# Half tables from seven block products instead of eight, with the sums of inputs and of weights on GpSimd

## The edit

A unit of 250 rows is seen as two by two blocks A11..A22 (125 rows by 512 inputs) and the weights as B11..B22 (512 by 512). Seven block products give the four results, as in Strassen's method with Winograd's sums: operands A11, S2, A12, S3, S1, A22, S4 meet B11, T2, B21, T3, T1, T4, B22. GpSimd makes the weights' sums T during the first two layers (to DRAM), and the inputs' sums S for every unit, from one buffer for the raw piece. Banks A, B, C hold several partial results in turn, which ScalarE and VectorE copy or add into an output ring. At a change of weights each of the seven products has its own 512 by 512 block, in two parts of 1024 columns; GpSimd makes the low part of the second. SyncE stores the results. All loops are unrolled. Lookups, fold and top layers keep their work in other places of the memory.

```diff
+X_A11, X_S2, X_A12, X_S3, X_S1, X_A22, X_S4 = range(PRODUCTS)
+W_B11, W_T2, W_B21, W_T3, W_T1, W_T4, W_B22 = range(PRODUCTS)
+BANK_OF = [BANK_A, BANK_B, BANK_A, BANK_B, BANK_C, BANK_B, BANK_C]
...
+                def load_unit(u):   # SyncE
+                    if u < UNITS:
...
+                            sp.wait_ge(operand_split, PRODUCTS * u)
...
+                        sp.dma_start(x_piece, src).then_inc(unit_landed, 16)
...
+                for u in range(UNITS):
...
+                    store(u, "C11")
+                    if changes:
+                        for i in range(6, 10):
+                            load_block(first + i)
+                    load_unit(u + 2)
+                    store(u, "C22")
...
+                def unit_sums(u):   # GpSimd
+                    pool.wait_ge(unit_landed, 16 * (u + 1))
+                    if u:
+                        pool.wait_ge(operand_split, PRODUCTS * u)
+                    pool.tensor_tensor(S3, A11, A21, ALU.subtract).then_inc(x_sums, 1)
+                    pool.tensor_tensor(S1, A21, A22, ALU.add).then_inc(x_sums, 1)
+                    pool.wait_ge(x_sums, 4 * u + 2)
+                    pool.tensor_tensor(S2, S1, A11, ALU.subtract).then_inc(x_sums, 1)
+                    pool.wait_ge(x_sums, 4 * u + 3)
+                    pool.tensor_tensor(S4, A12, S2, ALU.subtract).then_inc(x_sums, 1)
+                unit_sums(0)
+                for u in range(UNITS):
+                    s = HALF_UNITS[u].weights
+                    if u + 1 < UNITS:
+                        unit_sums(u + 1)
+                    if u == LAST_UNIT[s] and s + 1 < SETS:
+                        for o in range(PRODUCTS):
+                            weights_lo(pool, set_block(s + 1, o, 1))
...
+                def operand_hi(u, o):   # ScalarE
+                    i = PRODUCTS * u + o
+                    if i >= X_PLACES:   # 11
+                        act.wait_ge(products, i - X_PLACES + 1)
...
+                    act.activation(operand(i)[0], raw_operand[o], ACT.Copy).then_inc(operand_rounded, 1)
...
+                def u2(u):   # VectorE
+                    dve.wait_ge(first_copied, u + 1)
+                    dve.wait_ge(products, PRODUCTS * u + X_S2 + 1)
+                    wait_place(dve, u, "C12")
+                    dve.tensor_tensor(result_at(u, "C12"), bank_at(u, BANK_B), right_first(u), ALU.add).then_inc(u2_done, 1)
...
+                for u in range(UNITS):
...
+                    if u:
+                        c12(u - 1)
+                    first_biased(u)
+                    if follows:
+                        operand_lo(u + 1, 0)
+                        operand_lo(u + 1, 1)
+                    u2(u)
+                    if changes:
+                        set_weights_lo(s + 1, 0)
+                    if follows:
+                        operand_lo(u + 1, 2)
...
+                    c22(u)
+                    if changes:
+                        set_weights_lo(s + 1, 3)
+                    if follows:
+                        operand_lo(u + 1, 5)
+                        operand_lo(u + 1, 6)
+                    c21(u)
+                    if changes:
+                        for o in range(4, PRODUCTS):
+                            set_weights_lo(s + 1, o)
...
+                def half_product(u, o):   # TensorE
...
+                    pe.wait_ge(operand_split, i + 1)
...
+                    elif o == X_A12:
+                        pe.wait_ge(first_copied, u + 1)
+                    elif o == X_S3:
+                        pe.wait_ge(u2_done, u + 1)
...
+                    elif o == X_A22:
+                        pe.wait_ge(u3_done, u + 1)
+                    else:
+                        pe.wait_ge(done["C22"], u + 1)
...
+                    for kb in range(HALF_KB):
+                        op = three_passes(half_bank(u, which)[0:ROWS, :], (x_hi[:, kb, :], x_lo[:, kb, :]),
+                                          (w_hi[:, kb, :], w_lo[:, kb, :]), opens and kb == 0, kb == HALF_KB - 1, not opens)
```

More of the change, by code:

```diff
@@ L65 @@
 NCOLS = COL_WT3 + M2
[L68 to L103, removed]
+PRODUCTS = 7
@@ new lines, with __init__ @@
+class HalfUnit:
+    def __init__(self, weights, field, k, first_piece, bias):
+        self.weights, self.field, self.k, self.bias = weights, field, k, bias
+        self.made = first_piece is None
+        self.piece = (PIECES[2] if field == 3 else 0) + k if self.made else first_piece + k
+HALF_UNITS = [HalfUnit(w, f, k, first, bias) for w, f, first, bias in TABLES for k in range(PIECES[f])]
+UNITS = len(HALF_UNITS)
+FIRST_UNIT = [min(u for u in range(UNITS) if HALF_UNITS[u].weights == s) for s in range(SETS)]
@@ new lines @@
+LAST_UNIT = [max(u for u in range(UNITS) if HALF_UNITS[u].weights == s) for s in range(SETS)]
+OUT_PLACES = 5
+RESULTS = ("C11", "C21", "C12", "C22")
+PLACE, STORED_BEFORE = [], []
+_place = {"C21": 0, "B": 1, "C12": 2, "C11": 3, "C22": 4}
+_stores = [0] * OUT_PLACES
+for _u in range(UNITS):
+    PLACE.append(dict(_place))
+    STORED_BEFORE.append({r: _stores[p] for r, p in _place.items()})
+    for _r in RESULTS:
+        _stores[_place[_r]] += 1
+    _place = {"C21": _place["C11"], "B": _place["C22"], "C12": _place["C21"], "C11": _place["C12"], "C22": _place["B"]}
@@ L199, in table_path @@
[L199 to L206, removed]
+        sums_t = dram("sums_t", [SETS, 4, 2, P, H])
+        first = first_loads.slab
+        slab = Slab(nc, ctx, "slab", 6 * 4 * BLOCK + X_PLACES * BLOCK + 7 * BLOCK // 2 + OUT_PLACES * BLOCK // 2 + BLOCK)
@@ new lines, in table_path @@
+        slots = [slab.place(f"w_slot{i}", [P, 4 * H], 4 * i * BLOCK, F32R) for i in range(4)]
+        slots.append(first.place("w_slot4", [P, 4 * H], 0, F32R))
+        slots += [slab.place(f"w_slot{i}", [P, 4 * H], 4 * (i - 1) * BLOCK, F32R) for i in range(5, 7)]
+        parts = [first.place(f"w_part{i}", [P, H], i * BLOCK) for i in range(4)]
+        SLOT_OF = [4, 5, 6, 0, 1, 2, 3]
+        AT_X = 24 * BLOCK
+        AT_NEW = AT_X + X_PLACES * BLOCK
+        AT_OUT = AT_NEW + 7 * BLOCK // 2
@@ new lines, in half_weights, with x_places @@
+        def half_weights(o):
+            at = slots[SLOT_OF[o]]
+            return [at[:, i * 2 * H:(i + 1) * 2 * H].rearrange("p (k c) -> p k c", k=HALF_KB) for i in range(2)]
+        def x_places(first, last):
+            return wide(x_ring[:, first:last, :].rearrange("p a c -> p (a c)"))
+        not_x = [[wide(slots[5][:]), wide(slots[6][:])], [x_places(3, 7), x_places(7, 11)]]
+        fold_x = [[x_places(5, 7), x_places(7, 9)], [x_places(0, 2), x_places(2, 4)]]
+        top_low = first.place("top_low", [P, 4 * H], 4 * BLOCK, F32R)
@@ new lines, in table_path, with operand @@
+        top_x = [[wide(slots[3][:]), wide(top_low[:])], [x_places(0, 4), x_places(5, 9)]]
+        z_hi, z_lo = wide(slots[4][:]), wide(slots[5][:])
+        folded = [[wide(slots[6][:]), wide(slots[0][:])], [wide(slots[1][:]), wide(slots[2][:])]]
+        def operand(i):
+            at = x_ring[:, i % X_PLACES, :]
+            return [at[:, part * N1:part * N1 + HALF_KB * ROWS].rearrange("p (k c) -> p k c", k=HALF_KB) for part in range(2)]
+        x_piece = wide(x_new[:, 0:KB * COLS])
+        x_made = [x_new[:, KB * COLS + i * HALF_KB * ROWS:KB * COLS + (i + 1) * HALF_KB * ROWS]
+                  .rearrange("p (k c) -> p k c", k=HALF_KB) for i in range(3)]
@@ L236, in table_path @@
[L236 to L257, removed]
+        def half_bank(u, which):
+            return bank[(0 if u % 2 else 4) + which]
+        x_first_landed, w_landed = first_loads.x_landed, first_loads.w_landed
@@ new lines, in table_path @@
+        parts_landed = sem("parts_landed")
+        sums_made = sem("sums_made")
+        sums_stored = sem("sums_stored")
+        unit_landed = sem("unit_landed")
+        x_sums = sem("x_sums")
+        operand_rounded = sem("operand_rounded")
+        operand_split = sem("operand_split")
+        products = sem("products")
+        first_copied = sem("first_copied")
+        done = {r: sem(f"{r}_done") for r in RESULTS}
+        u2_done, u3_done = sem("u2_done"), sem("u3_done")
+        half_stored = [sem(f"half_stored{i}") for i in range(OUT_PLACES)]
@@ new lines, in load_unit @@
+                def load_unit(u):
+                    if u < UNITS:
+                        sp.wait_ge(x_split, 2 * NOT_PIECES)
+                        if u:
+                            sp.wait_ge(operand_split, PRODUCTS * u)
+                        src = t["x_pieces"][HALF_UNITS[u].piece]
+                        if HALF_UNITS[u].made:
+                            src = tanh_t[HALF_UNITS[u].piece]
+                            for ring in range(4):
+                                sp.wait_ge(not_stored[ring], 16 * NOT_GROUPS // 4)
+                        sp.dma_start(x_piece, src).then_inc(unit_landed, 16)
+                    elif u < UNITS + FOLD_UNITS:
+                        sp.wait_ge(operand_split, PRODUCTS * UNITS)
```

(277 more changed lines are left out.)

600 lines of the change are left out of this document (309 added, 291 removed).

## The program it belongs to

```python
# per row: e[f] = tbl_f[ids[:, f]], f = 0..7, width 1024, batch 2048
t2, t3 = tanh(relu(e[2, 3] @ Wn1 + bn1) @ Wn2 + bn2)        # "not" fields
and_out = sum over pairs (0,1), (2,3): relu(v0 @ Wa1[:1024] + v1 @ Wa1[1024:] + ba1) @ Wa2 + ba2
or_out  = relu(e4 @ Wo1[:1024] + e5 @ Wo1[1024:] + bo1) @ Wo2 + bo2
z = (and_out + or_out + e6 + e7) / 5
y = relu(relu([z, dense] @ W_top1 + b_top1) @ W_top2 + b_top2) @ W_top3
```

## Where the time went without the edit

| | |
|---|---|
| median of 3 runs | 1557.29 us (1548.76 to 1559.11) |
| span of the profiled execution | 1559.9 us |
| TensorE busy | 1526.6 us (98%) |
| VectorE busy | 467.4 us (30%) |
| ScalarE busy | 273.0 us (17%) |
| GpSimd busy | 174.2 us (11%) |

### Its profile

One profiled execution on the slowest core, in us unless ns is written; L12 is line 12 of the kernel. 1 busy time (PEld: TensorE's weight loads), 2 busy tenths in 40 slices (PEclk: granted clock), 3 DMA queues, 4 the chain that ended last, 5 costly groups with the idle time before them and its releaser, 6 DMA issues.

```text
span 1559.9 us, 16328 instructions
## 1 busy us (share of the span) xinstructions
PE 1526.6 (98%) x6764; PEld 1229.7 (79%) x6764; DVE 467.4 (30%) x443; ACT 273.0 (17%) x405; POOL 174.2 (11%) x146
## 2 busy tenths in 40 slices
PE   6999999999999999999999999999999899999998
PEld 5888888888887777777777777777887777787775
DVE  4311122111122231142222331101345544435350
ACT  3111131111221131131111221111112221222121
POOL 0000000000000000000000023200004434435330
PEclk9999999999999999999999999999999999999999
DMA  7422144222243253263222352423216656647440
GB/s 286 159 100 77 69 136 169 104 101 98 76 176 99 72 199 107 73 220 99 99 99 72 109 210 98 131 96 100 94 70 212 202 185 192 203 147 245 137 161 2
DMA packets 72666, 206.09 MB, mean 132 GB/s; under 512 B 6536, under 2 KB 27144, under 8 KB 71584
## 3 DMA queue, kind: packets, MB, share of 16 engines
q1 hardware_dynamic: 16760, 86.86, 16.0%
q0 software_dynamic: 18432, 67.12, 13.5%
q10 hardware_dynamic: 37416, 51.32, 10.0%
HBM read 155.09 MB, written 50.18 MB: 132 GB/s over the span
## 4 chain that ended last, share of the span: by engine, by line
PE 94%; DMA 2%; DVE 2%; POOL 1%; issue 1%; ACT 0%; SPq 0%; POOLq 0%; ACTq 0%; DVEq 0%
PE bank L809 30%; PE bank L811 30%; PE bank L810 30%; PE bank L893 3%; DMA stage<-half,ids_now 2%; PE bank L928 1%; POOL stage L423 1%; DVE stage L748 1%; PE bank L938 0%; DMA stage<-x_pieces_in 0%; DMA stage<-w_blocks_in 0%; DVE stage L757 0%; PE bank L867 0%; PE bank L909 0%; DVE x_lo L771 0%
## 5 line engine op out<-in xcount | busy, mean ns | idle before, releaser
L809 PE MATMUL bank<-x_hi,w_hi 128*128 128x500 f32 (+2 forms) x904 | 356.3, 394 | 13.1 <-DVE w_lo L333 13.1
L809 PE MATMUL bank<-w_hi,x_hi 128*125 128x512 f32 x928 | 365.6, 394 | 0.3 <-DVE w_lo L333 0.3
L810 PE MATMUL bank<-w_lo,x_hi 128*125 128x512 f32 x928 | 365.2, 394 | 0.0
L811 PE MATMUL bank<-w_hi,x_lo 128*125 128x512 f32 x928 | 365.1, 393 | 0.0
L811 PE MATMUL bank<-x_hi,w_lo 128*128 128x500 f32 (+2 forms) x904 | 352.9, 390 | 0.0
L810 PE MATMUL bank<-x_lo,w_hi 128*128 128x500 f32 (+2 forms) x904 | 352.7, 390 | 0.0
L635 DVE CAST x_hi<-stage 128x2000 fp32r<-128x2000 f32 (+1 forms) x57 | 69.3, 1217 | 501.0 <-PE bank L811 482.2
L809 PEld LDWEIGHTS bank<-x_hi,w_hi 128*128 128x128 f32 x904 | 172.6, 191 | 47.3 <-issue 13.6
L809 PEld LDWEIGHTS bank<-w_hi,x_hi 128*125 128x125 f32 x928 | 171.7, 185 | 44.4 <-issue 0.7
L811 PEld LDWEIGHTS bank<-w_hi,x_lo 128*125 128x125 f32 x928 | 171.7, 185 | 43.9
L810 PEld LDWEIGHTS bank<-w_lo,x_hi 128*125 128x125 f32 x928 | 172.2, 186 | 42.9
(11 more groups left out here) (63 smaller groups left out, 864.5 us busy)
## 6 DMA issues: line engine op xcount, KB each, us to landing
stage<-x_pieces_in SPq DMA_DIRECT2D x29, 1000.0 KB, 5.5
half<-small ACTq DMA_DIRECT2D x116, 250.0 KB
stage<-w_blocks_in SPq DMA_DIRECT2D x52, 512.0 KB, 4.3
hidden_t<-small ACTq DMA_DIRECT2D x40, 250.0 KB
stage<-hidden_t SPq DMA_DIRECT2D x10, 1000.0 KB, 5.2
tanh_t<-small ACTq DMA_DIRECT2D x40, 250.0 KB
stage<-tanh_t SPq DMA_DIRECT2D x10, 1000.0 KB, 4.8
stage<-fold_pieces_in SPq DMA_DIRECT2D x8, 1024.0 KB, 4.8
```

What stands on the lines that cost most here:

```text
L809: pe.matmul(out, s_hi, m_hi, start=start, stop=False)
L810: pe.matmul(out, s_hi, m_lo, start=False, stop=False)
L811: return pe.matmul(out, s_lo, m_hi, start=False, stop=stop)
```

## Timing with the edit

New time over old: 1.0223, so slower.

The changed kernel takes 1590.22 us (median of 4 runs, 1582.82 to 1594.26) against 1557.58 us before: ratio 1.0223, 95% interval 1.0181 to 1.0264, 32.6 us slower.

A forecast was written before the change was run, and what follows sets the result against it. TensorE was taken to bound the half-table stage. Its 565 us plus 33, 3 x 18 and 10 gave 662 us for 646, and with a few us for the clock 1580 us in all, range 1540 to 1612.

The forecast's parts named there:

- TensorE's own saving: Half-table stage: 84 matmuls per unit in place of 96 save 2.8 us, 81 us in all, if TensorE never waits.
- A ring in every unit: Half-table stage: load, GpSimd's sums and u2 form a loop of 20.8 us per unit, 1.3 above TensorE's; 33 us in all.
- GpSimd's sum of 500 columns: Each of GpSimd's three input sums per unit was estimated at 1.85 us, 5.5 us for three.
- Three changes, 18 us each: At each change of weights GpSimd subtracts blocks before its sums, so u2 comes 13 to 20 us late; 3 x 18 us.
- GpSimd's seven subtractions: At each change of weights GpSimd subtracts seven blocks, 25.6 us, ahead of the next sums.
- The first unit waits some 10 us for the second piece: Start of the half-table stage: a wait of some 10 us for the second input piece.
- A few us for the clock: Half-table stage: a few us more where TensorE's clock falls in the waits.

## Looking back

### Why the prediction was right, and which terms were off

The main cause of the measured time is what happens at the three changes of weights. With them left out the kernel took 1515.4 us, 75 us less than the changed kernel and 2.9% under the kernel before. Seven products in place of eight take 81 us of work from TensorE at the full clock. Against that stand, by the run without changes, 75 us for the changes, 19 us of other waits in the stage (10 of them in the first unit), 13 us that TensorE was busy beyond 565 even there, and 7 us behind the stage: about 114, and so 33 us slower.

- *TensorE's own saving, 2.8 us per unit, 81 us.* Right: in quiet stretches 86 matmuls fill 20 us, 0.23 us each, with no idle time.
- *A ring in every unit, 20.8 us against TensorE's 19.5, 33 us in all: the next piece lands, GpSimd makes three sums, and only then comes u2, VectorE's addition that TensorE's fourth product waits for.* Such waits were there, the size was off. With no changes of weights the waits for u2 were 12.8 us in the whole stage, 7.0 of them in the first unit, so the ring cost some 6 us. The mis-sized term was GpSimd's sum of 500 columns: 1.13, 1.45 and 1.26 us, 3.8 for three, not 5.5; with it, and the load at 5.7 us, the ring's sum is 19.5 us, level with TensorE. It had been scaled from a row of 1024 columns at 3.65 us; here 1024 columns took 2.72 us on the mean. The Trainium skill, GPSIMD Engine Reference, section 3.1, measures 4497 ns for a two-input add of 2048 fp32 columns. Scaled, that is an estimate of 1.1 us for 500; in this trace the first sum agrees with 1.13 us, and the other two took longer, 1.45 and 1.26.
- *Three changes, 18 us each, since GpSimd subtracts seven blocks ahead of its next sums and u2 comes late.* The place was right, the size too small (75 us for three, with the clock, against 54), and the step named was not the main one. The longest wait of each change was for the 0.58 us copy of the first product, which frees the bank that the third product goes on in. ScalarE (VectorE in sets with a bias) ran its program in order and had the last blocks of weights ahead of that copy. Moving the weights of the last two products behind it took 26 us off (1564.0).
- Those blocks were late in good part because SyncE issued them behind the next piece of 1 MB, for which it had waited 5.9 us until VectorE had split the old one. At the first change the last two blocks landed 11.4 us after their issue, and 5.6 with the piece issued behind them. Issuing the piece last took 18 to 22 us off (1568.0); cutting ten of the fourteen loads to 8 of 1024 columns, with the order kept, took 2 (1588.5): the waits for the copy fell from 42 to 28 us together, and other waits grew.
- *GpSimd's seven subtractions.* They cost 19 us, with VectorE making all fourteen instead (1571.0). The waits that shrank were those for u2 (19.2 to 9.6 us) and u3, its like for the sixth product (9.6 to 3.9), and VectorE's subtraction of 1024 columns of weights fell from 1.73 us on the mean beside GpSimd to 1.22. These causes overlap: order and GpSimd's part together gave 1553.5, 37 us, not 45.
- *The first unit waits some 10 us for the second piece.* Right: 2.8 us for the first copy and 6.9 for u2.
- *A few us for the clock.* Too small. TensorE was busy 590.5 us of the stage where its matmuls at 0.232 us make 565. With no changes it was 578.0, so the changes make 12.5 us of that; the other 13, at a granted clock of 0.99, the runs do not split. Behind the 14.2 us wait the granted clock was 0.59 over 20 us, part of it at 1.2 in place of 2.4 GHz. That stretch held 26 matmuls in 10.28 us busy, 0.40 us each in place of 0.23.
- *Not forecast:* the stages behind the half tables took 7 us more (469 us for 462), and as much with no changes of weights. TensorE was busy 447.6 us of it in place of 442.0. The runs do not tell why.

That the sum came out within 10 us of the time is in part luck: too large a ring (33 us forecast) stood beside changes and a clock that were too small. What stays open: with order and GpSimd's part both mended the changes still cost some 38 us over the kernel without them (1553.5 to 1515.4). Of the stage, TensorE idled 48 us there against 20 without changes, and was busy 588 against 578. At the first and the third change ScalarE waited 5.1 and 7.9 us for the next piece just ahead of the first copy, since in its program the rounding of that piece's first operand stands there; this was not changed in any run. Nor was the order with the piece last tried together with the other two.

### What to carry to other kernels

An algorithm with fewer products can give its gain back where operands are exchanged: cost the change of weights as a stage of its own, with each engine's program in order. A short copy that frees a bank must not stand behind work whose load is still to land, and small urgent loads must not be issued behind a large one that waits for something else. Shrinking the bytes of late loads gained little here (2 us) while they kept their place behind the large one.

### What the runs showed of the hardware

VectorE and GpSimd hold each other up when both subtract two operands in SBUF. At the first change of weights, with GpSimd idle, VectorE took 1.21 us for 1024 columns and 0.67 for 500; just before, while GpSimd was in its subtractions from 550.70 to 556.44 us, the same took 3.29 and 2.87 us:

```profile
550.89 3.29 DVE L400 TENSOR_TENSOR w_slot<-w_raw,w_slot 128x1024 fp32r<-128x1024 f32 x1
554.11 2.87 DVE L864 TENSOR_TENSOR x_ring<-x_new,x_ring 128x500 fp32r<-128x500 f32 x1
...
557.50 1.21 DVE L400 TENSOR_TENSOR w_slot<-w_raw,w_slot 128x1024 fp32r<-128x1024 f32 x1
558.64 0.67 DVE L864 TENSOR_TENSOR x_ring<-x_new,x_ring 128x500 fp32r<-128x500 f32 x1
```

```profile
550.70 5.74 POOL L400 TENSOR_TENSOR w_slot<-w_raw,w_slot 128x1024 fp32r<-128x1024 f32 x2 [1.45 <-ACT w_slot L656]
```

The Trainium skill, SBUF — State Buffer, section "SBUF: two separate sides", says that a VectorE operation with two SBUF inputs and a GpSimd operation that reads SBUF take a shared pair of ports in turn, each for its whole length. By that rule VectorE's 2.87 us are a wait for GpSimd's end and then about 0.6 us of its own, and this trace agrees: it ended at 556.98 us, 0.54 behind GpSimd.
